# Output projection and routing: half of the statistics on ACT, routing groups of 4, 4, 4, 4, 8, 8 tiles, first eight x tiles fetched in attention's last step

## The diff under test

Statistics of the even pairs but the last go from DVE to ACT: the mean comes from a Copy with an accumulator, the variance from a Square with an accumulator. The routing groups become 4, 4, 4, 4, 8, 8 tiles in place of 4, 4, 4, 4, 6, 6, 4, so the last two groups of 8 tiles are ranked and positioned inside the expert slots (before, groups of 6 and 4). The positions of the first four groups are taken two pairs after the group's last pair in place of one. The x rows of the first eight tiles are fetched in attention's last step into a part of the arena that holds the spent values of batch 3, and `add` reads them there. ACT's first normalization of rows moves ahead of its last statistics.

```diff
-GROUPS = (4, 4, 4, 4, 6, 6, 4)
+GROUPS = (4, 4, 4, 4, 8, 8)
...
+        x_early = arena[:, late + (BATCH - 1) * KB * DIM:late + BATCH * KB * DIM].rearrange("p (t n) -> p t n", t=KB)
+        s_xe0 = sem("first_x_rows_loaded")
...
+        def load_early(sp):
+
+            sp.wait_ge(s_vq, NQ)
+            sp.dma_start(x_early[:, :, :], x[0:KB * P, :].rearrange("(t p) n -> p t n", p=P)).then_inc(s_xe0, 16)
...
+                        load_early(sp)
                     Q = n + 2
...
         FT = sum(FIRST)
-        assert starts[NG] == NT and all(k % 2 == 0 and k <= G for k in GROUPS) and all(k == 4 for k in FIRST)
+        assert starts[NG] == NT and all(k % 2 == 0 and k <= G for k in GROUPS)
+        ends_at = [starts[g + 1] // 2 - 1 for g in range(NG)]
+        BY_ACT = [u for u in range(NP - 1) if u % 2 == 0]
+
+        def tiles_by(act, u):
+
+            return 2 * sum((m in BY_ACT) == act for m in range(u))
+
         assert (FT * P - NE * (P - 1) + P - 1) // P >= FIRST_SLOTS
         REST = NSLOT - FIRST_SLOTS
...
-                for h in range(2 * NT // G):
+                place_out(sp, NQ - 1, o_last)
+                for h in range(2, 2 * NT // G):
                     t = h * G // 2
                     sp.dma_start(xr[:, t:t + G // 2, 0:DIM],
                                  x[t * P:(t + G // 2) * P, :].rearrange("(t p) n -> p t n", p=P)).then_inc(s_x[h], 16)
-                    if h == 0:
-                        place_out(sp, NQ - 1, o_last)
                     if h == 4:
...
-                    act.wait_ge(s_v, starts[g + 1])
+                    act.wait_ge(s_v, tiles_by(False, starts[g + 1] // 2))
+                    act.wait_ge(s_va, tiles_by(True, starts[g + 1] // 2))
                     act.activation(sd[:, 0, of(g)], mv[:, of(g), 1], ACT.Sqrt, bias=eps).then_inc(s_sd, 1)
                     if g == 0:
                         act.wait_ge(s_pre, 6)
...
-                for w in range(NP):
-                    if w == NP - 1 - RD:
+                def stats(u):
+                    act.wait_ge(s_x2, u + 1)
+                    for t in (2 * u, 2 * u + 1):
+                        i = t % 2
+                        act.activation(junk[:, i, :], xr[:, t, 0:DIM], ACT.Copy, scale=1.0 / (HD * DIM),
+                                       accum_out=am[:, t:t + 1]).then_inc(s_am, 1)
+                    if tiles_by(True, u):
+                        act.wait_ge(s_va, tiles_by(True, u))
+                    for t in (2 * u, 2 * u + 1):
+                        done = tiles_by(True, u) + t % 2 + 1
+                        act.wait_ge(s_am, done)
+                        act.activation(junk[:, 2 + t % 2, :], xr[:, t, 0:DIM], ACT.Square, bias=am[:, t:t + 1], scale=-1.0 / HD,
+                                       accum_out=mv[:, t, 1:2]).then_inc(s_va, 1)
+                    act.activation(mv[:, 2 * u:2 * u + 2, 0], am[:, 2 * u:2 * u + 2], ACT.Copy, scale=float(HD)).then_inc(s_ma, 1)
+
+                for u in range(NP - 1):
+                    if u == NP - 3:
+                        act.wait_ge(s_fl, 32)
                         act.wait_ge(s_tab, 2)
-                    if NP - 1 - RD <= w < NP - 1:
-                        expert_of(act, Step(w - (NP - 1 - RD)), known)
+                        normalize(Step(0))
+                        for S in range(RD):
+                            expert_of(act, Step(S), known)
+                    if u in BY_ACT:
+                        stats(u)
                     for g in range(NG - 2):
-                        if w == starts[g + 1] // 2 + (1 if g < FIRST_GROUPS else 3):
+                        if u == ends_at[g]:
                             roots(g)
-                act.wait_ge(s_fl, 32)
-                act.wait_ge(s_tab, 2)
-                normalize(Step(0))
 
                 def turned_rows(S):
...
+                    before = x_early[:, n - 1:n + 1, :] if n < KB else two
                     dve.wait_ge(s_pj, n + 1)
-                    dve.wait_ge(s_x[2 * n // G], 16)
-                    dve.tensor_tensor(two, ps_p[:, at:at + 2, 0:DIM], two, ALU.add).then_inc(s_x2, 1)
+                    dve.wait_ge(s_xe0 if n < KB else s_x[2 * n // G], 16)
+                    dve.tensor_tensor(two, ps_p[:, at:at + 2, 0:DIM], before, ALU.add).then_inc(s_x2, 1)
                     dve.tensor_tensor(xl[:, n - 1:n + 1, :], ps_p[:, at:at + 2, DIM:DIM + NE], xl[:, n - 1:n + 1, :],
                                       ALU.add).then_inc(s_lg, 1)
 
                 def stats(u):
+                    before = tiles_by(False, u)
                     dve.wait_ge(s_x2, u + 1)
-                    if u >= 2:
-                        dve.wait_ge(s_v, 2 * u - 2)
-                    for t in (2 * u, 2 * u + 1):
-                        dve.bn_stats(st[:, t % R, :], xr[:, t, 0:DIM]).then_inc(s_bn, 1)
-                    for t in (2 * u, 2 * u + 1):
-                        dve.wait_ge(s_bn, t + 1)
-                        dve.bn_aggr(mv[:, t, :], st[:, t % R, :]).then_inc(s_v, 1)
+                    if before >= R:
+                        dve.wait_ge(s_v, before + 2 - R)
+                    for i in range(2):
+                        dve.bn_stats(st[:, (before + i) % R, :], xr[:, 2 * u + i, 0:DIM]).then_inc(s_bn, 1)
+                    for i in range(2):
+                        dve.wait_ge(s_bn, before + i + 1)
+                        dve.bn_aggr(mv[:, 2 * u + i, :], st[:, (before + i) % R, :]).then_inc(s_v, 1)
 
                 def one_hot(g):
...
+                    dve.wait_ge(s_ma, tiles_by(True, starts[g + 1] // 2) // 2)
...
-                    if u % 2 == 0 and 2 <= u <= 2 * FIRST_GROUPS:
-                        positions(u // 2 - 1)
-                        row_scalars(u // 2 - 1)
-                    if u % 2 == 1 and u < 2 * FIRST_GROUPS:
-                        one_hot(u // 2)
-                    if u < 2 * FIRST_GROUPS:
+                    for g in range(NG - 2):
+                        if u == ends_at[g] + 2:
+                            positions(g)
+                            row_scalars(g)
+                            if g == FIRST_GROUPS - 1:
+                                first_table()
+                    for g in range(NG - 1):
+                        if u == ends_at[g] + (0 if g < FIRST_GROUPS else 2):
+                            one_hot(g)
+                    if u < NP - 1 and u not in BY_ACT:
                         stats(u)
-                    if u == 2 * FIRST_GROUPS:
-                        first_table()
-                    if u > 2 * FIRST_GROUPS:
-                        stats(u - 1)
-                    if u == starts[FIRST_GROUPS + 1] // 2:
-                        one_hot(FIRST_GROUPS)
-                    if u in (2 * FIRST_GROUPS + 2, 2 * FIRST_GROUPS + 4):
+                    if u in (NP - 4, NP - 2):
                         dve.wait_ge(s_tab, 2)
-                        expert_of(dve, Step(u // 2 - FIRST_GROUPS - 1), known)
-                    if u == starts[FIRST_GROUPS + 1] // 2 + 2:
-                        positions(FIRST_GROUPS)
-                        row_scalars(FIRST_GROUPS)
-                    if u == starts[FIRST_GROUPS + 2] // 2:
-                        one_hot(FIRST_GROUPS + 1)
+                        expert_of(dve, Step((u - (NP - 4)) // 2), known)
                 def tail(S):
                     if S.within(NSLOT):
...
-                        if w == starts[g + 1] // 2 + (0 if g < FIRST_GROUPS else 2):
+                        if w == ends_at[g] + 1:
                             rank_products(g)
```

More of the change, by code:

```diff
@@ L342, in program @@
                                  keep_bias_logits, weight_logits, keep_weight_logits, pay_d, s_pad0, s_pad,
-                                 o_late, s_vq, s_oe, s_oc, s_dc, place_out, invert_sums, store_inverse, spread_inverse, normalize_out)
+                                 o_late, s_vq, s_oe, s_oc, s_dc, place_out, invert_sums, store_inverse, spread_inverse, normalize_out, load_early)
         col = ctx.enter_context(nc.sbuf_tensor("ffn_columns", [P, NE, 2 * DC + FC], F32))
@@ L361, in program @@
                             wp, bp3, ones3, xl, o_feat, arena[:, spare:NE * WCOLS], arena[:, spare - 2 * W2C:spare], s_b3, out, gate,
-                            o_late[:, 0, :], w_exp, s_late, s_nm, place_out, invert_sums, store_inverse, spread_inverse, normalize_out)
+                            o_late[:, 0, :], w_exp, s_late, s_nm, place_out, invert_sums, store_inverse, spread_inverse, normalize_out, x_early, s_xe0)
 def load_stack(sp, Q, qs, ks, parts_d, s_stk, steps=range(STACK_LOADS)):
@@ L400, in phase_project_attend @@
                          keep_bias_logits, weight_logits, keep_weight_logits, pay_d, s_pad0, s_pad,
-                         o_late, s_vq, s_oe, s_oc, s_dc, place_out, invert_sums, store_inverse, spread_inverse, normalize_out):
```

(10 more changed lines are left out.)

## What the kernel has to compute

```python
def _L0_ffn_ref(input_features, centroids, ln_g, ln_b, w1, b1, w2, b2):
    ...
    x = input_features.reshape(-1, Df)
    aff = x @ centroids.T
    assign = jnp.argmax(aff, axis=1)
    order = jnp.argsort(assign)
    xs = x[order]
    es = assign[order]
    alpha = jax.nn.sigmoid(jnp.take_along_axis(aff[order], es[:, None], axis=1))
    ...
    for e in range(nE):
        h = _layernorm(xs, ln_g[e], ln_b[e])
        h = jax.nn.relu(h @ w1[e].T + b1[e])
        ye = xs + h @ w2[e].T + b2[e]
        y = y + jnp.where((es == e)[:, None], ye, 0.0)
    out_sorted = alpha * y + (1.0 - alpha) * xs
    ...
x = L0_attn_x
x = x + _L0_attn_ref(_layernorm(x, axis=-1), L0_attn_qkv_w, L0_attn_qkv_b, L0_attn_proj_w, L0_attn_proj_b)
x = x + _L0_ffn_ref(_layernorm(x, axis=-1), L0_ffn_centroids, L0_ffn_ln_g, L0_ffn_ln_b, L0_ffn_w1, L0_ffn_b1, L0_ffn_w2, L0_ffn_b2)
return x
```

## Baseline

| what | value |
|---|---|
| time, median of three runs | 879.9 us |
| time of the profiled execution, and its span | 879.23 us, 877.5 us |
| PE, DVE, ACT, POOL busy over the span | 93%, 69%, 57%, 39% |
| last attention work on ACT | 541.5 us |
| start to start of two projection pairs on PE with nothing to wait for | 2.30 us |
| the first slot's matmuls begin on PE | 593.85 us |
| the slots' first matmuls after that | 597.61, 605.69, 612.93, 620.18, 627.42, 634.67 us |
| PE busy in 634 to 864 us | 224.5 of 230.0 us |
| PE, DVE, ACT busy in 541 to 577 us | 29.5, 27.6, 3.8 of 36.0 us |

### One profiled run, no edit

How to read it: one execution, slowest core, us unless ns; L and a number is a source line. 1 busy time by engine, 2 the same in 40 slices (tenths; PEclk the granted TensorE clock), 3 DMA queues, 4 the chain that set the end, 5 groups by cost and what they waited for, 6 DMA issues and landing times. The chain is left out here.

```text
span 877.5 us, 24359 instructions
## 1 busy us (share of the span) xinstructions
PE 819.4 (93%) x8788; PEld 501.2 (57%) x8789; DVE 602.4 (69%) x1161; ACT 496.1 (57%) x1175; POOL 340.9 (39%) x476
## 2 busy tenths in 40 slices
PE   6999859999989999999999988879999999999984
PEld 4555433444434444434444433559999999999853
DVE  5888999898878898888889811876733333333442
ACT  4767427777777777778777786014333333333331
POOL 9999663343233433324343431445211111144211
PEclk9999978999999999999999999999999999999998
DMA  8577532553443333323333312887655555555550
GB/s 283 178 233 256 174 113 76 178 171 90 99 95 88 97 90 97 74 71 86 90 98 89 124 33 72 251 300 246 226 187 180 180 180 180 180 181 181 177 168 4
DMA packets 63354, 128.90 MB, mean 147 GB/s; under 512 B 16981, under 2 KB 44246, under 8 KB 56982
## 3 DMA queue, kind: packets, MB, share of 16 engines
q1 hardware_dynamic: 59094, 112.53, 42.8%
q0 software_dynamic: 4160, 15.03, 4.7%
HBM read 99.89 MB, written 22.98 MB: 140 GB/s over the span
## 5 line engine op out<-in xcount | busy, mean ns | idle before, releaser
L917 ACT ACTIVATE arena<-ps_pair 128x512 f32<-128x512 f32 (+2 forms) x640 | 308.5, 565 | 99.1 <-PE ps_pair L1240 95.9
L997 DVE TENSOR_REDUCE B_block_max<-ps_item 128x8 f32<-128x1024 f32 x288 | 338.1, 1220 | 31.3 <-PE ps_item L1144 30.4
L1240 PE MATMUL ps_pair<-q_stack,k_stack 99*32 99x512 bf16 (+7 forms) x3072 | 191.1, 332 | 9.2 <-ACT arena L917 5.5
L831 POOL TENSOR_SCALAR_AFFINE_SELECT arena<-arena 128x256 f32<-128x256 f32 x256 | 102.9, 408 | 164.0 <-ACT arena L917 159.8
L1240 PEld LDWEIGHTS ps_pair<-q_stack,k_stack 99*32 99x32 bf16 (+1 forms) x3072 | 78.8, 96 | 134.2 <-ACT arena L917 88.7
L1257 PE MATMUL ps_pair<-arena,B_v_quad 128*32 128x512 f32 (+3 forms) x1536 | 154.1, 494 | 1.2 <-ACT B_oacc L936 0.5
L2037 PEld LDWEIGHTS C_bank<-arena 128*128 128x128 f32 x1024 | 119.2, 192 | 1.5
L2037 PE MATMUL C_bank<-arena 128*128 128x128 f32 x1024 | 119.6, 275 | 0.0
L2061 PE MATMUL C_ps_p<-arena 128*128 x512 | 115.9, 379 | 0.0
L1144 PE MATMUL ps_item<-k_stack,q_stack 64*128 64x128 bf16 (+2 forms) x1280 | 105.9, 266 | 10.4 <-DVE B_block_max L997 8.3
L2061 PEld LDWEIGHTS C_ps_p<-arena 128*128 128x128 f32 x512 | 94.8, 190 | 11.7
(11 more groups left out here) (204 smaller groups left out, 775.9 us busy)
## 6 DMA issues: line engine op xcount, KB each, us to landing
arena<-in_w_exp SPq DMA_DIRECT2D x41, 1024.0 KB, 4.9
qk_parts<-arena SPq DMA_DIRECT2D x32, 384.0 KB, 3.5
q_stack<-qk_parts SPq DMA_DIRECT2D x96, 128.0 KB, 3.0
k_stack<-qk_parts SPq DMA_DIRECT2D x64, 128.0 KB, 3.0
arena<-in_w_exp POOLq DMA_DIRECT2D x6, 1024.0 KB, 7.0
rows<-payload SPq DMA_DIRECT2D x32, 130.5 KB
arena<-in_x SPq DMA_DIRECT2D x8, 512.0 KB, 4.8
arena<-in_x_feat SPq DMA_DIRECT2D x8, 512.0 KB, 5.7
```

What stands on the lines that cost most here:

```text
L831: pool.affine_select(out=block_p, in_=block_p, compare_op=ALU.is_ge, fill=0.0, base=0, pattern=[[0, 2], [1, P]], channel_multiplier=-1).th ...
L917: act.activation(pr[s % PR][:, h:h + 2 * n - 1:2, 0:W], ps_s[(EXPS * Q.const + exps_to[s] + u) % R][:, 0:n * W].rearrange("p (h n) -> p h ...
L997: dve.tensor_reduce(bmx[:, g:QH:GH, first:first + 3 * gap + 1:gap], src[:, :, :].rearrange("p c (b n) -> p c b n", n=P), AX.X, ALU.max).th ...
L1240: mm = pe.matmul(bank[at:at + 32, :], ks[rows, r, half, bass.ds(g * SEQ + kb * P + at, 32)], qs[rows, r, half, bass.ds(g * SEQ + c * QW + ...
```

## Forecast, written ahead of the run

PE is full from the first expert slot on, so time is that slot's start plus later PE stalls: 879.9 + 0.5 (start) + 6 (stall) + about 0.3 (clock) = 886.7 us, range 882.0 to 890.0 us.

## On the chip

Run time went up by 0.94%.

The changed kernel takes 889.07 us (median of 11 runs, 886.07 to 892.55) against 879.92 us of the kernel before in the same comparison. The ratio is 1.0094, with a 95% interval of 1.0068 to 1.0119: slower by 6.0 to 10.5 us. The profiled execution of the changed kernel took 887.87 us, its span is 886.1 us (877.5 before).

A forecast was written before the change was run, and what follows sets the result against it.

The forecast's parts named there:

- the start of the expert stage gains nothing: Projection stage: first add about 2.3 us sooner, but positions one pair (2.30 us) later; lighter statistics shorten nothing.
- the start would be 0.5 us later: First expert slot: the fourth group's scatter begins within 1.5 us of 573.74, rather later; 0.5 us added.
- six more scatters cost 7.7 us: POOL in the expert slots: sixteen tiles scattered instead of ten, six more at 1.28 us each, 7.7 us.
- this scatter lands some 5 us after its issue: First scatter to out: read as landed by 620.75 us before the change, now about 7 us after DVE needs it.
- DVE had almost no slack and would now wait about 7 us: DVE's third result, at 620.95 us before: the scatter landed just ahead; now it lands about 7 us too late.
- PE stalls about 6 us: PE, behind DVE's relu of the fifth slot: one stall of about 6 us, not won back since PE is full afterwards.
- loses 0.3 us more to the clock: PE after the stall: about 0.3 us added for a lower clock.
- some 1 us of slack lay ahead of PE: Fifth slot's relu frees the bank that PE needs at about 629.3 us: 1.1 us of slack.
- the forecast 6.3 us: Expert slots: PE's stall of about 6 us plus about 0.3 us for a lower clock after it.

## Review

### Why the kernel became slower, and where the prediction was right and wrong

The main cause is one wait. With routing groups of 8 and 8 tiles, POOL issues sixteen scatters to the payload inside the expert slots, where it issued ten, before it issues the first scatter of a result to `out`. DVE's third result needs the buffer that this scatter reads, and waited 5.87 us for it; PE then waited 4.36 us for DVE, and ran its next matmuls at half the clock. The slot took 14.23 us in place of 7.25 us, and PE, busy nearly without a gap from there to the end, did not win these 7.0 us back. With groups of 6, 6 and 4 tiles put back alone, the time fell from 889.07 to 879.68 us; with groups of 8 and 8 put alone into the kernel before, it rose to 884.41 us, from 879.70 us for that kernel measured beside it. Four result buffers in place of two, with the groups left at 8 and 8, brought 880.08 us, which shows that it is the wait for the buffer that costs, and not the scatters.

The prediction was 886.7 us, in a range of 882.0 to 890.0 us, and the time is 889.07 us. Its steps:

- That the start of the expert stage gains nothing from the early x and from DVE's lighter work, because positions are taken one pair later. This was borne out. With the groups put back, the kernel is level with the one before (ratio 1.001, 0.9989 to 1.003), though its first add comes 2.4 us sooner after attention's end. With the positions also moved one pair earlier, the first slot came 2.7 us sooner (50.58 against 53.30 us after attention's end) and the time fell to 876.02 us, ratio 0.9961 (0.9944 to 0.9979). No run shows apart what the lighter statistics do.
- That the start would be 0.5 us later: small, and near what single executions can tell. Counted from attention's end the first slot came 1.6 us later in the changed kernel (53.96 against 52.36 us), 0.9 us later with the groups put back and 0.4 us later with four result buffers.
- That six more scatters cost 7.7 us at 1.28 us each: near. The sixteen took 21.25 us, 1.33 us each, and the first scatter to `out` was issued 8.7 us later after the first slot than before (30.13 against 21.47 us).
- That this scatter lands some 5 us after its issue, so that DVE had almost no slack and would now wait about 7 us: mis-sized. Before, the landing took 4.5 us and left DVE 1.1 us of slack; the row of the next scatter, from which the 5 us were read, stands 0.9 us behind the landing. In the changed kernel the landing took only 2.5 us. So DVE's wait is 8.7 us of later issue, less 2.0 us of shorter landing, less 1.1 us of slack: 5.6 us, near the 5.87 us measured. The Trainium skill, in "DMA: Bandwidth & Descriptors", section "Anatomy of one DMA", puts the fixed part of a GpSimd-issued DMA at about 2.0 us, most of it the receipt of the write; the 2.5 us here is near that, and the 4.5 us of the same scatter in the kernel before is not.
- That PE stalls about 6 us, and loses 0.3 us more to the clock: both sizes were off, in opposite directions. The stall was 4.36 us, as DVE's wait was shorter and some 1 us of slack lay ahead of PE, as forecast. The slow clock and what hangs on it took another 2.6 us; no row had been given for the 0.3 us. The sum, 7.0 us, is near the forecast 6.3 us by luck, since the two errors cancel in part.

So the mechanism and its place were right, and the landing with its slack and the clock were the terms mis-sized. In the two profiled executions the spans differ by 8.6 us: 1.6 us arose before attention's end and are not the change's, 1.6 us from there to the first slot, 6.8 us from the first to the seventh slot, and what follows was 1.4 us shorter.

### What to carry to other kernels

When work is moved later on an in-order queue, look for the first item behind it and for the buffer that it frees: here six scatters moved behind the start of the expert slots cost nothing in themselves, and 7 us through a ring of two buffers. Count how many buffers the lateness must be bridged with; two more buffers of 128 rows took the loss away with the queue left as it was. And when one part of a change saves a wait (x fetched early) while another postpones its consumer by a step of the same length, they can cancel, as they did here: move the consumer back before the saving is judged.

### What the runs showed of the hardware

Two stalls of nearly equal length had unequal prices. After 3.54 us of idle PE the granted clock stayed at 1.00 and sixteen matmuls took 2.05 us; around and after one of 4.36 us, which ended at 636.74 us, it stood at 0.61 from 634 to 638 us and at 0.54 from 638 to 642 us, and the same sixteen took 3.78 us. Nor does the length of the last idle time decide: in the projection stage of the changed kernel eight matmuls took 3.61 us after 1.95 us of idle PE, against 2.05 us at full clock, and those of the last pair took 3.89 us after idle times of 3.93 and 1.77 us. What decides between the two outcomes was not tested.

POOL's indirect scatter of one tile, issued 1.27 us apart when undisturbed, took 1.33 us on average over the sixteen in the expert slots (single ones 1.15 to 1.30 us busy in place of 0.96 us).

The same scatter, the first to `out`, had landings of very unequal length. It took 2.5 us in each of the two kernels where DVE stood still for it; the DMA engines moved 102 and 154 GB/s in the 3 us around it. It took 4.5 us in the kernel before, 4.1 and 4.5 us in the two kernels with the groups put back and 6.2 us with four result buffers, and there they moved 236 to 258 GB/s in the stretch of the landing. Longer landings and more traffic go together here; that the one causes the other was not tested. A wait computed from a landing of the kernel before can so be off by 2 us.
